# Edge weights and the column table of a graph layer in PSUM instead of SBUF

**Trace summary.** One profiled execution on the slowest core, in us unless ns is written; L12 is line 12 of the kernel. 1 busy time (PEld: TensorE's weight loads), 2 busy tenths in 40 slices (PEclk: granted clock), 3 DMA queues, 4 the chain that ended last, 5 costly groups with the idle time before them and its releaser, 6 DMA issues.

```text
span 1173.1 us, 27115 instructions
## 1 busy us (share of the span) xinstructions
PE 1055.1 (90%) x8001; PEld 995.9 (85%) x8002; DVE 765.2 (65%) x1940; ACT 629.0 (54%) x1948; POOL 644.5 (55%) x700
## 2 busy tenths in 40 slices
PE   1367999999999999999998988799999999999993
PEld 1267999999999999999888975699999999999992
DVE  5887999998999999998885558333333333333330
ACT  3319555555555555555444760555555555555550
POOL 2474777777777777777751310345444444444431
PEclk8578999999999999999999997899999999999997
DMA  6532333333333333333320335483222222222224
GB/s 153 164 91 61 101 106 110 109 106 106 110 104 112 107 107 109 110 109 98 101 77 1 95 120 190 149 298 79 36 37 37 37 36 36 36 36 38 36 30 123
DMA packets 47379, 108.52 MB, mean 93 GB/s; under 512 B 13814, under 2 KB 24871, under 8 KB 45160
## 3 DMA queue, kind: packets, MB, share of 16 engines
q0 software_dynamic: 30720, 69.24, 23.8%
q1 hardware_dynamic: 16308, 37.47, 9.9%
q10 hardware_dynamic: 308, 1.28, 0.3%
HBM read 90.88 MB, written 20.27 MB: 95 GB/s over the span
## 4 chain that ended last, share of the span: by engine, by line
PE 47%; POOL 23%; issue 15%; DVE 6%; ACT 3%; DMA 3%; SPq 1%; POOLq 0%; DVEq 0%; ACTq 0%
POOL xg L549 23%; PE ps L950 17%; PE ps L964 16%; PE ps L800 4%; PE ps L853 1%; PE ps L849 1%; PE ps L934 1%; DMA xg<-xn_rows,idx_st 1%; DMA x_sb<-in_x 1%; PE ps L878 1%; PE ps L692 1%; PE ps L850 1%; PE ps L728 1%; ACT xn_sb L1006 1%; DVE row_hot L1776 1%
## 5 line engine op out<-in xcount | busy, mean ns | idle before, releaser
L549 POOL DMA_INDIRECT xg<-xn_rows,idx_st x416 | 425.6, 1023 | 173.6 <-issue 124.6
L800 PE MATMUL ps<-sel,xg 128*128 128x120 f32 x2496 | 300.3, 278 | 11.2 <-DVE agg L1550 10.6
L800 PEld LDWEIGHTS ps<-sel,xg 128*128 128x128 f32 x2496 | 286.4, 192 | 24.1 <-issue 19.9
L950 PEld LDWEIGHTS ps<-xst,w_st 128*128 128x128 f32 x1792 | 210.5, 194 | 5.5 <-issue 2.8
L950 PE MATMUL ps<-xst,w_st 128*128 128x128 f32 x1792 | 211.1, 277 | 2.2 <-ACT ht_sb L1259 1.6
L1259 ACT ACTIVATE ht_sb<-ps,b_cur 128x128 f32<-128x128 f32 x448 | 127.7, 368 | 156.4 <-PE ps L950 156.4
L964 PE MATMUL ps<-w_sb,ht_sb 128*128 x896 | 202.8, 380 | 0.8 <-DVE y_sb L1835 0.8
L619 POOL DMA_INDIRECT sum_rows<-y_sb,put_st x56 | 109.9, 1962 | 149.2 <-DVE y_sb L1838 139.4
L964 PEld LDWEIGHTS ps<-w_sb,ht_sb 128*128 128x128 f32 x896 | 166.9, 191 | 21.1 <-issue 1.2
L1104 ACT ACTIVATE e<-ps,neg_top 128x65 f32<-128x65 f32 x416 | 125.3, 319 | 56.8 <-DVE neg_top L1445 56.6
L1076 ACT ACTIVATE zt<-ps 128x512 f32<-128x512 f32 x104 | 62.8, 604 | 165.2 <-PE ps L713 165.2
(11 more groups left out here) (270 smaller groups left out, 1354.2 us busy)
## 6 DMA issues: line engine op xcount, KB each, us to landing
w_sb<-in_L_ffn_W SPq DMA_DIRECT2D x16, 1024.0 KB, 6.6
xg<-xn_rows,idx_st POOLq DMA_INDIRECT x416, 2.8
x_sb<-in_x SPq DMA_DIRECT2D x5, 560.0 KB
xn_rows<-xn_sb SPq DMA_DIRECT2D x5, 560.0 KB
xn_t<-xn_rows SPq DMA_DIRECT2D x25, 112.0 KB
expert_in_rows<-xf_sb SPq DMA_DIRECT2D x12, 224.0 KB
sum_rows<-x_sb SPq DMA_DIRECT2D x12, 224.0 KB
out<-sum_rows SPq DMA_DIRECT2D x3, 560.0 KB
```

The source lines that it names most:

```text
L549: pool.indirect_dma_start(xg[:, s, tt, M:M + D], None, xn_dram, bass.IndirectOffsetOnAxis(ap=idx_st[:, s, tt:tt + 1], axis=0)).then_inc(ma ...
L800: mm = pe.matmul(ps3[:, s, col:col + n], xg[:, r, tt, lhs0:lhs0 + 128], sel[:, s, lo:lo + n], start=(tt == 0), stop=(tt == TG - 1))
L950: mm = pe.matmul(h_of(c), w1_st[:, s, kc, c, :], xst[:, s, kc, :], start=(kc == 0), stop=(kc == 1))
```

**Timings so far.**

| | before |
|---|---|
| median of 3 runs | 1174.04 us (1173.92 to 1175.55) |
| profiled execution, its own time | 1174.88 us |
| its span in the trace | 1173.1 us |
| mean granted clock of TensorE | 0.957 |
| TensorE matmul busy | 1055.1 us (90%) |
| VectorE busy | 765.2 us (65%) |
| ScalarE busy | 629.0 us (54%) |
| GpSimd busy | 644.5 us (55%) |
| share of the last-ending chain, GpSimd's gather (L549) | 23% |

**Task.**

```python
r = edge_vector / (norm(edge_vector) + 1e-12)
h0, h1 = lin(fctp(lin_src(x[src]), sqrt(3) * r))
sc = leaky_relu(h0) @ lin_scalar_w * INV_MUL
act = softmax(concat([sc, zeros(E, 192)]), axis=-1)
o0, o1 = fctp(h0, h1, sqrt(3) * r)
msgs = act * concat([o0, o1.reshape(E, 192)], axis=-1)
agg = segment_sum(msgs, dst, num_segments=3125)
```

**Change tried.** The five weights per edge (`coef`) leave SBUF for columns 384 to 403 of each of the two PSUM banks whose columns 0 to 359 the scatter fills, and a copy of the table of forty numbers stands behind them in columns 404 to 443. VectorE writes the table there once per bank. The reciprocal, the weight and the vector weights are written to PSUM and read from it; the comparison reads the table, and the weighting the five weights, from PSUM. The wait for the scatter of two groups back moves from before the weighting to before the norm, since the weights now share the bank with that scatter's sums.

```diff
--- before.py
+++ after.py
@@ -218,7 +218,6 @@
         neg_top = sb(loop, "neg_top", [128, 2, TG])
         exp_sum = sb(loop, "exp_sum", [128, 2, TG])
         norm = sb(loop, "norm", [128, TG])
-        coef = sb(loop, "coef", [128, 2, TG, 5])
         hot = sb(loop, "hot", [128, 2, TG, WIN])
         sel = sb(loop, "sel", [128, 2, (TG * 5 + 1) * WIN])
         xn_t = sb(loop, "xn_t", [P, D])
@@ -409,6 +408,14 @@
         def f_bank(s):
             return ps2[:, 0, s * 512:(s + 1) * 512]
 
+        def coef_ps(s):
+
+            return ps3[:, s, 384:384 + TG * 5].rearrange("p (t k) -> p t k", k=5)
+
+        def iota_ps(s):
+
+            return ps3[:, s, 404:404 + WIN]
+
         def score_ps(s):
             return ps2[:, 1, s * 512:s * 512 + TG * (M + 1)]
 
@@ -1452,7 +1459,7 @@
                 if not isinstance(i, int) or o >= 2:
                     dve.wait_ge(main.sel, RING * i + o - 1)
                 loc = edge_loc[:, bass.ds(TG * (RING * i + o), TG)].unsqueeze(2).to_broadcast([128, TG, WIN])
-                dve.tensor_tensor(hot[:, o % 2, :, :], iota_w[:, :].unsqueeze(1).to_broadcast([128, TG, WIN]), loc,
+                dve.tensor_tensor(hot[:, o % 2, :, :], iota_ps(o % 2).unsqueeze(1).to_broadcast([128, TG, WIN]), loc,
                                   ALU.is_equal).then_inc(main.hot, 1)
 
             def hidden(i, o):
@@ -1476,6 +1483,8 @@
                     return
                 g = RING * i + o
                 dve.wait_ge(main.exp, g + 1)
+                if not isinstance(i, int) or o >= 2:
+                    dve.wait_ge(main.scattered, g - 1)
                 if not isinstance(i, int) or o >= 1:
                     dve.wait_ge(main.norm, 3 * g)
                 norm_of(o % 2).then_inc(main.norm, 1)
@@ -1485,14 +1494,14 @@
                 if not group(i, o):
                     return
                 dve.wait_ge(main.norm, 3 * (RING * i + o) + 1)
-                dve.reciprocal(coef[:, o % 2, :, 4], norm[:, :]).then_inc(main.norm, 1)
+                dve.reciprocal(coef_ps(o % 2)[:, :, 4], norm[:, :]).then_inc(main.norm, 1)
 
             def weights(i, o):
 
                 if not group(i, o):
                     return
                 dve.wait_ge(main.norm, 3 * (RING * i + o) + 2)
-                dve.tensor_tensor(coef[:, o % 2, :, 3], e0[:, o % 2, :, M], coef[:, o % 2, :, 4],
+                dve.tensor_tensor(coef_ps(o % 2)[:, :, 3], e0[:, o % 2, :, M], coef_ps(o % 2)[:, :, 4],
                                   ALU.mult).then_inc(main.norm, 1)
 
             def vector_weights(i, o):
@@ -1504,8 +1513,8 @@
                 vector_weights_of(o % 2, g).then_inc(main.coef, 1)
 
             def vector_weights_of(s, g):
-                return dve.tensor_tensor(coef[:, s, :, 0:3], edge_r[:, bass.ds(TG * g, TG), :],
-                                         coef[:, s, :, 3].unsqueeze(2).to_broadcast([128, TG, 3]), ALU.mult)
+                return dve.tensor_tensor(coef_ps(s)[:, :, 0:3], edge_r[:, bass.ds(TG * g, TG), :],
+                                         coef_ps(s)[:, :, 3].unsqueeze(2).to_broadcast([128, TG, 3]), ALU.mult)
 
             def messages(i, o):
 
@@ -1522,8 +1531,6 @@
                 if not group(i, o):
                     return
                 g = RING * i + o
-                if not isinstance(i, int) or o >= 2:
-                    dve.wait_ge(main.scattered, g - 1)
                 dve.wait_ge(main.hot, g + 1)
                 dve.wait_ge(main.coef, g + 1)
                 weigh_of(o % 2).then_inc(main.sel, 1)
@@ -1531,7 +1538,7 @@
             def weigh_of(s):
                 return dve.tensor_tensor(sel[:, s, 0:TG * 5 * WIN].rearrange("p (t k w) -> p t k w", t=TG, k=5),
                                          hot[:, s, :, :].unsqueeze(2).to_broadcast([128, TG, 5, WIN]),
-                                         coef[:, s, :, :].unsqueeze(3).to_broadcast([128, TG, 5, WIN]), ALU.mult)
+                                         coef_ps(s).unsqueeze(3).to_broadcast([128, TG, 5, WIN]), ALU.mult)
 
             def add(i, o):
 
@@ -1568,6 +1575,8 @@
             def kv_sums():
 
                 dve.wait_ge(rows_ready, 1)
+                for c in (0, 1):
+                    dve.tensor_copy(iota_ps(c), iota_w[:, :])
                 dve.tensor_tensor(kv_tmp[:, 0, :, :], ps3[:, :, 0:128], kv_wt[:, 0, :, :], ALU.mult)
                 own(dve.tensor_tensor(kv_wt[:, 1, :, :], ps3[:, :, 256:384], kv_wt[:, 1, :, :], ALU.mult))
                 own(dve.tensor_tensor(kv_tmp[:, 0, :, :], kv_tmp[:, 0, :, :], kv_tmp[:, 1, :, :], ALU.add))
@@ -1644,9 +1653,9 @@
                     dve.wait_ge(wide.exp, g + 1)
                     norm_of(0).then_inc(wide.norm, 1)
                     dve.wait_ge(wide.norm, 3 * g + 1)
-                    dve.reciprocal(coef[:, 0, :, 4], norm[:, :]).then_inc(wide.norm, 1)
+                    dve.reciprocal(coef_ps(0)[:, :, 4], norm[:, :]).then_inc(wide.norm, 1)
                     dve.wait_ge(wide.norm, 3 * g + 2)
-                    dve.tensor_tensor(coef[:, 0, :, 3], e0[:, 0, :, M], coef[:, 0, :, 4], ALU.mult).then_inc(wide.norm, 1)
+                    dve.tensor_tensor(coef_ps(0)[:, :, 3], e0[:, 0, :, M], coef_ps(0)[:, :, 4], ALU.mult).then_inc(wide.norm, 1)
                     dve.wait_ge(wide.norm, 3 * g + 3)
                     vector_weights_of(0, g).then_inc(wide.coef, 1)
                     dve.wait_ge(wide.o0, 2 * g + 2)
```

**Outcome.** New time over old: 0.9846, so faster.

The changed kernel takes 1154.86 us (median of 8 runs, 1152.85 to 1156.6) against 1173.98 us (1169.76 to 1175.55): ratio 0.9846, interval 0.9828 to 0.9863. That is faster by 19 us. The profiled execution took 1154.81 us with a span of 1153.1 us.

A forecast was written before the change was run, and what follows sets the result against it. The prediction took GpSimd's gathers to bound the edge loop. Of at most 416 x 0.05 = 21 us of gather lengthening, two thirds, 14 us, was to come through: 1174 - 14 = 1160 us, range 1152 to 1172.

The forecast's parts named there:

- the gathers are the pace: Edge loop: GpSimd's gathers set the pace, four with their gaps making 5.2 us per group of 512 edges.
- the multiplication holds them up: Weighting of one-hot columns, both inputs in SBUF: a gather starting during it waits, taking 1.31 us against 0.95 undisturbed.
- VectorE's own instructions keep their length in PSUM: Edge loop: VectorE's cost should hardly move with a PSUM input, about 1.05 ns per element plus 140 ns.
- the way in which the change could have been slower: Small chained PSUM accesses cost some 70 ns more each, VectorE becomes the pace: about 1183 us; chance of slower 0.09.
- the share of the gain that comes through: Whole kernel: two thirds of the at most 21 us saved on gathers, 14 us, shortens the time.
- Other VectorE instructions with two SBUF inputs were to take over the hindering: Discount reason: products, messages and leaky step still read SBUF twice and can hit a gather's start; no separate size.
- VectorE's 0.3 us of slack per group: Discount reason: VectorE has only 18.3/61 = 0.3 us slack per group, which groups with a mixed row use up.
- The most of 21 us: Ceiling on the gain: average gather stands 50 ns above 0.95 us, times 416 gathers, 21 us.

**Why the prediction was right, and what it undersized.**

The main cause of the 19 us (1173.98 to 1154.86 us) is that the multiplication of the one-hot columns by the weights no longer reads both inputs from SBUF, and so no longer holds up the gathers that GpSimd starts while it runs. With only the weights moved to PSUM, and the table of numbers left in SBUF, the kernel took 1155.07 us. With only the table moved it took 1171.23 us, with only the wait moved 1174.87 us, and the kernel before took 1173.04 us beside them. Between 120 and 600 us the gathers' time above their undisturbed 0.945 us fell from 24.4 to 3.8 us. Of that, 15.1 us is the lengthening of gathers that start during the multiplication, which is gone. The other 5.5 us is lengthening by other VectorE instructions, whose places against the gathers shifted; that part is read from the traces, and no run isolates it.

**That the gathers are the pace** was right. The prediction read it from GpSimd, which waits for nothing but its own 0.3 us between two gathers, while VectorE waits for gathered rows. The gathers' busy time fell by 20.4 us (425.6 to 405.2 us) and the span by 20.0 us. No instruction in the loop became cheaper by anything like that: the multiplication takes 979 ns against 981, and the largest change, in the comparison, is 9 ns.

**That the multiplication holds them up** was right, and the prediction got it from one gather of 1.31 us against 0.95. The trace of before says more exactly how. Five of VectorE's longer instructions in the loop read both inputs from SBUF and met a gather's start with at least 0.13 us to go. In all 125 cases between 120 and 600 us in which one of them had been running for 0.036 us or more at that start, the gather was longer by what was left of it, less 0.116 to 0.130 us. So it ends as if it had begun anew about 0.12 us before the end of VectorE's instruction. The 25 gathers that started within 0.026 us of such an instruction's start took 0.949 us at most, and the 163 that none of them met with 0.13 us to go, but into which one began, 0.946 us on average and 0.955 us at most. What matters is who is running at the gather's start, not how much the two overlap. That the multiplication held the gathers up, and no longer does, agrees with the Trainium skill, the page "SBUF — State Buffer", section "Who interferes with whom", which says that a VectorE instruction with two SBUF inputs contends with a GpSimd instruction that reads SBUF, and one with at most one SBUF input, outside certain faster modes (the 2-port perf modes), does not. The gather is such a reader, since it takes its row numbers (`idx_st`) from SBUF. Of 90 gathers that started during the multiplication after the change, none took over 0.01 us more than an undisturbed one. The section also has whichever came first block the other for its whole instruction. The trace shows that of VectorE's instruction, but not of the gather: the 55 products that began later than 0.15 us into a gather, in the kernel before, took 0.957 to 0.960 us, against 0.961 us for all products.

**That VectorE's own instructions keep their length in PSUM** was right, the small chained ones too: the reciprocal takes 171 ns against 170 before, the weight 152 against 159, the three vector weights 175 against 177, the comparison 313 against 322. That also closes the way in which the change could have been slower, 70 ns more for each small instruction. Only the norm, which was in SBUF before and after, is longer, 172 against 162 ns. The moved wait costs at most a little: 1.0016 times the time before, interval 1.0001 to 1.0032, when it is moved alone.

**The term that was sized too small** is the share of the gain that comes through. The prediction took at most 21 us of lengthening away and let two thirds of it, 14 us, reach the end, for 1160 us. It was 19 us (1154.86 us), nearly all of the 20.6 us by which the lengthening fell in the loop. Two reasons were given for the discount, and neither weighed that much.

- Other VectorE instructions with two SBUF inputs were to take over the hindering. They did not: outside the multiplication the lengthening went from 9.3 us to 3.8 us between 120 and 600 us. The trace suggests why: the products start when rows have landed, so they keep a place against the gathers (4.6 us before, 3.2 us after), and the messages met the start of no gather instead of 19. The leaky step, which was named beside them, met none in either kernel with 0.13 us to go. Nothing was run that shifts these instructions on purpose, so that part of the explanation is read from the trace, not shown by an experiment.
- VectorE's 0.3 us of slack per group was to be used up. Half of it was: its wait for gathered rows fell from 18.3 us in 61 groups to 9.8 us in 64, that is from 0.30 to 0.15 us a group, while GpSimd never waited for VectorE between 200 and 520 us.

The most of 21 us was also low as a ceiling for the edge loop. It put the mean of 999 ns from 200 to 520 us against 950 ns. Against 945 ns, the lengthening between 120 and 600 us alone came to 24.4 us. Over all 416 gathers the mean was 1023 ns, but 7.4 us of their lengthening lies before 120 us, and the change did not take that away (8.3 us after). The edge stage became 21.3 us shorter, and 1.3 us of that was lost behind it.

**The table of forty numbers** adds almost nothing. On its own it brought 0.17% (interval 0.05% to 0.3%), and with the weights already in PSUM no difference can be seen: 1155.07 us without it and 1154.86 us with it. The comparison lasts only 0.32 us, and so it holds a gather up for little: the 26 gathers that started during it before were longer by 1.1 us in all.

**What to carry to other kernels.**

When GpSimd issues indirect gathers back to back and sets the pace, list its gathers in order of time and look at those that take longer than the shortest: if each starts inside a VectorE instruction with two SBUF inputs, move one input of the longest such instruction to PSUM, even a small broadcast one (here 20 numbers per partition for an instruction of 800 elements). It cost VectorE nothing, and the gain found here, 19 us, lay between the lengthening by that one instruction (15.2 us) and that of all gathers in the loop (24.4 us). Take the sum over the whole stage that the change touches, and not beyond it, and check the slack of the engine next in line (here VectorE's wait for rows halved).

**What the runs showed of the hardware beyond what was expected.**

- The hold-up is sharp: in the kernel before, 125 of 125 gathers that started 0.036 us or more into a VectorE instruction with two SBUF inputs, with at least 0.13 us of it to go, were longer by its rest less 0.116 to 0.130 us. Those that started up to 0.026 us after such an instruction (25 of them, 0.949 us at most), and those that no such instruction met with 0.13 us to go, but into which one began (163, 0.955 us at most), were hardly lengthened.
- One input of 800 elements read from PSUM with a broadcast, where before it came from SBUF, changed the instruction from 981 to 979 ns; writes of 4 elements per partition to PSUM took 152 and 171 ns, where the same to SBUF had taken 159 and 170.
